# A graph network's third-layer weight product as seven block products, with the last normalisation statistics moved

**Trace summary.** How to read it: one execution, slowest core, us unless ns; L and a number is a source line. 1 busy time by engine, 2 the same in 40 slices (tenths; PEclk the granted TensorE clock), 3 DMA queues, 4 the chain that set the end, 5 groups by cost and what they waited for, 6 DMA issues and landing times.

```text
span 895.6 us, 15948 instructions
## 1 busy us (share of the span) xinstructions
PE 798.7 (89%) x5363; PEld 520.7 (58%) x5363; DVE 580.3 (65%) x3083; ACT 506.1 (57%) x958; POOL 338.6 (38%) x498
## 2 busy tenths in 40 slices
PE   3767888888999999998699898889899999999898
PEld 1443434744687456864458544666648748747646
DVE  3899898798889998999799977346700710700101
ACT  2676594576656665675466564684555454434531
POOL 3566212465556655567356575501400210200000
PEclk9999999899999999999899999999999999999999
DMA  8000000000000000000000000000000100100101
GB/s 359 11 1 1 0 0 1 1 1 1 1 1 1 0 2 1 1 1 1 0 1 1 1 1 1 0 1 2 3 1 2 49 1 1 49 2 1 49 1 47
DMA packets 3409, 13.49 MB, mean 15 GB/s; under 512 B 512, under 2 KB 512, under 8 KB 2688
## 3 DMA queue, kind: packets, MB, share of 16 engines
q1 hardware_dynamic: 3328, 12.48, 3.5%
HBM read 8.28 MB, written 4.19 MB: 14 GB/s over the span
## 4 chain that ended last, share of the span: by engine, by line
PE 53%; DVE 27%; ACT 8%; POOL 6%; issue 4%; DMA 0%; DVEq 0%; SPq 0%; ACTq 0%; POOLq 0%
PE PS L531 53%; POOL BIG L1224 4%; ACT BIG L1080 2%; DVE ST L1933 2%; DVE X L2148 2%; ACT T L992 2%; ACT T L1046 2%; ACT BIG L1104 1%; DVE stats L1888 1%; POOL sc L1164 1%; DVE Fq L1712 1%; ACT T L984 1%; DVE S L1451 1%; POOL H L1224 1%; DVE wcol L1448 1%
## 5 line engine op out<-in xcount | busy, mean ns | idle before, releaser
L531 PE MATMUL PS<-BIG,wts 128*128 128x512 f32 (+2 forms) x952 | 340.0, 499 | 11.1 <-ACT BIG L1080 5.3
L1224 POOL TENSOR_TENSOR BIG<-BIG 128x256 f32<-128x256 f32 (+2 forms) x226 | 216.2, 965 | 146.8 <-ACT BIG L1080 84.9
L531 PEld LDWEIGHTS PS<-BIG,wts 128*128 128x128 f32 x952 | 176.3, 192 | 133.0 <-issue 96.6
L1080 ACT ACTIVATE BIG<-PS,lbias 128x256 f32<-128x256 f32 (+2 forms) x312 | 162.0, 559 | 99.4 <-PE PS L531 97.4
L531 PE MATMUL PS<-H,wts 128*128 128x256 f32 (+2 forms) x312 | 111.0, 483 | 8.8 <-POOL H L1224 5.7
L984 ACT ACTIVATE BIG<-PS 128x1024 f32<-128x1024 f32 x64 | 64.8, 1023 | 87.6 <-PE PS L531 87.2
L2193 DVE COPY T<-PS 128x256 f32<-128x256 f32 x32 | 12.2, 419 | 137.0 <-PE PS L531 136.9
L531 PE MATMUL PS<-T,wts 128*128 128x512 f32 x192 | 97.1, 626 | 3.7 <-ACT T L984 3.2
L984 ACT ACTIVATE T<-PS 128x512 f32<-128x512 f32 (+1 forms) x96 | 48.3, 523 | 71.8 <-PE PS L531 71.8
L992 ACT ACTIVATE T<-X,shift,rstd 128x128 f32<-128x128 f32 x192 | 78.5, 482 | 10.2 <-POOL shift L1201 9.4
L531 PEld LDWEIGHTS PS<-H,wts 128*128 128x128 f32 x312 | 56.4, 192 | 43.4 <-issue 19.6
(11 more groups left out here) (336 smaller groups left out, 1236.5 us busy)
## 6 DMA issues: line engine op xcount, KB each, us to landing
X<-x_in SPq DMA_DIRECT2D x4, 1024.0 KB, 16.4
out<-X SPq DMA_DIRECT2D x16, 256.0 KB, 2.1
wts<-w_in SPq DMA_DIRECT2D x1, 3542.0 KB, 13.4
cst<-cst_in SPq DMA_DIRECT2D x1, 419.0 KB, 3.4
AA<-adj_in SPq DMA_DIRECT2D x2, 16.0 KB, 2.0
```

The costliest lines, as they stand in the source:

```text
L531: return nc.tensor.matmul(o, l, r, start=start, stop=stop)
L1080: nc.scalar.activation(LB[:, q, {"i": I_, "g": G_, "f": F_, "o": O_}[g], 0:n], PS[:, 3 * q + rank[q] % 3, 0:n], ACT.Tanh if g == "g" else ...
L1224: nc.gpsimd.tensor_tensor(out, a, b, op).then_inc(pool_set[q], 1)
```

**Timings so far.**

- time, median of 3 runs: 895.39 us (894.74 to 898.82)
- the profiled execution's own time: 897.53 us
- its span: 895.6 us
- TensorE matmuls busy: 798.7 us, 89%
- VectorE busy: 580.3 us, 65%
- ScalarE busy: 506.1 us, 57%
- GpSimd busy: 338.6 us, 38%
- chain that ended last, by engine: PE 53%, DVE 27%, ACT 8%, POOL 6%
- mean granted TensorE clock: 0.984

**Task.**

```python
def _L3_gnn_ref(x, adj, S, W1, W2, W3):          # S is adj
    def _slconv(x, adj, S, W):
        support = jnp.einsum('bnf,fh->bnh', x, W)
        weighting = adj * S
        return jnp.einsum('nm,bmh->bnh', weighting, support)
    h = jax.nn.relu(_slconv(x, adj, S, W1))      # 128 -> 256
    h = jax.nn.relu(_slconv(h, adj, S, W2))      # 256 -> 512
    return _slconv(h, adj, S, W3)                # 512 -> 128

h = relu(_layernorm(x)); x = x + _L0_gnn_ref(h, adj, ...)   # batch norms
h = relu(_layernorm(x)); x = x + _L1_gnn_ref(h, adj, ...)   # products, then LSTM windows of 1 to 4 nodes
h = relu(_layernorm(x)); x = x + _L2_gnn_ref(h, adj, ...)   # _, U = eigh(L_norm); out = U((U^T h W1 + b1)+ W2 + b2)
h = relu(_layernorm(x)); x = x + _L3_gnn_ref(h, adj, adj, ...)
```

**Modification.** There are two parts. In layer 3's second weight product each chunk's product is seen as a 2 by 2 block product (blocks of 128 by 256 of the weights, of 128 features by 256 tokens of the data) and made from seven block products in place of eight. GpSimd makes four sums of weight blocks once (`weights_summed`); VectorE makes four sums of data blocks per chunk (`data_sums`) and seven sums of products out of PSUM (`out_sums`); ScalarE copies the first product and applies the relu in place afterwards; the third weight product follows chunk by chunk (`last_product`) instead of behind all chunks. The layer normalisation statistics of the next groups are placed among these steps. In the interleaved stage the statistics of group 0 go from beside the factorisation in the second group's LSTM to behind it, ahead of group 1's; three places are shorter (48.5, 38.5 and 40.0 become 45.0, 38.0 and 37.0), and VectorE's LSTM rounds and the last norms begin one round earlier.

```diff
--- before.py
+++ after.py
@@ -146,6 +146,11 @@
 LNP3 = [n + "3" for n in LNP]
 
 
+PRODUCTS = ["p1", "p2", "p6", "p7", "p5", "p4", "p3"]
+DATA_SUMS = ["t1", "t3", "t2", "t4"]
+OUT_SUMS = ["c11", "u2", "u3", "c22", "u4", "c21", "c12"]
+
+
 def two_layers(before, start, ahead, middle, last):
 
 
@@ -166,18 +171,18 @@
 D_PE = two_layers(C_PE.end, of(0, "agg", "turn_h", "w1") + of(1, "agg") + of(0, "w2", "back") + of(1, "w1", "w2", "back")
                   + of(0, "mix1"),
                   lambda i: of(i + 2, "agg") + of(i, "mix3") + of(i + 2, "w1", "w2", "back") + of(i + 1, "mix1"),
-                  lambda i: of(i, "s1", "mix2", "s2a", "s2b", "s3"),
+                  lambda i: of(i, "s1", "mix2", *PRODUCTS, "s3"),
                   lambda i: of(i + 1, "mix1") * (i + 1 < ITER) + of(i, "mix3"))
 D_ACT = two_layers(C_ACT.end, of(0, "norm") + of(1, "norm") + of(0, "aggT", "hid") + of(1, "aggT", "hid")
                    + of(0, "norm3", "mix1T"),
                    lambda i: of(i + 1, "norm3") + of(i + 2, "aggT", "hid") + of(i + 1, "mix1T"),
-                   lambda i: of(i, "relu1", "mix2T", "relu2a") + of(i + 2, "norm") * (i + 2 < ITER) + of(i, "relu2b", "s3"),
+                   lambda i: of(i, "relu1", "mix2T", "p1") + of(i + 2, "norm") * (i + 2 < ITER) + of(i, "left", "right", "s3"),
                    lambda i: of(i + 1, "norm3", "mix1T") * (i + 1 < ITER))
 D_DVE = two_layers(C_DVE.end, of(0, "half", "add_h") + of(1, "half") + of(0, "o", "add", *LN3)
                    + of(1, "o", "add") + of(0, "half3"),
-                   lambda i: of(i + 2, *LN) + of(i + 1, *LN3) + of(i + 2, "half") + of(i, "add3") + of(i + 2, "o", "add")
+                   lambda i: of(i + 1, *LN3) + of(i + 2, "half") + of(i, "add3") + of(i + 2, "o", "add")
                    + of(i + 1, "half3"),
-                   lambda i: [],
+                   lambda i: of(i + 2, *LN) * (i + 2 < ITER) + of(i, *DATA_SUMS, *OUT_SUMS),
                    lambda i: of(i + 1, *LN3, "half3") * (i + 1 < ITER) + of(i, "add3"))
 A_POOL = Steps(BEGUN, WHOLE_LN)
 C_POOL = Order(A_POOL.end, [(0, n) for n in LNP + ["h"]])
@@ -199,9 +204,9 @@
 }
 NORMED = {(4, 0): (0, 1), (4, 1): (2, 3)}
 SCALED = {(0, 0): (0, 1), (0, 1): (2, 3)}
-ON_VECTOR = 7
-LAST_NORMED = {(7, 0): [(0, 0)], (7, 1): [(0, 1)], (8, 0): [(0, 2)], (8, 1): [(0, 3)],
-               (9, 0): [(1, 0)], (9, 1): [(1, 1)], (10, 0): [(1, 2)], (10, 1): [(1, 3)]}
+ON_VECTOR = 6
+LAST_NORMED = {(6, 0): [(0, 0)], (6, 1): [(0, 1)], (7, 0): [(0, 2)], (7, 1): [(0, 3)],
+               (8, 0): [(1, 0)], (8, 1): [(1, 1)], (9, 0): [(1, 2)], (9, 1): [(1, 3)]}
 DONE_BY = {"turn": "add", "turn_h": "add_h", "agg": "aggT", "g0": "relu0", "g1": "g1T", "agg2": "bias"}
 
 
@@ -253,8 +258,8 @@
 
 PACE = 3.6
 PACE_AV = 5.7
-PACE_GRID = [48.5, 38.5]
-PACE_TWIST = 40.0
+PACE_GRID = [45.0, 38.0]
+PACE_TWIST = 37.0
 PACE_SCAN = 14.0
 PACE_LAST = 8.0
 
@@ -274,8 +279,6 @@
 LN_STEP = 0.42
 
 NORM_BESIDE, NORM_LASTS, LAST_NORMS = 1.4, 20.0, 30.0
-
-NORM_0 = (0.4, 36.0)
 
 LEAD_IN = {"bn": (0.0, 0.75), "turn": (1.0, 0.75), "add": (2.0, 2.0), "shift": (5.4, 2.0), "norm": (5.6, 2.0),
            "agg": (7.4, 2.2), "aggT": (8.6, 2.3), "g0": (9.4, 2.4), "relu0": (10.5, 2.5), "g1": (11.3, 2.6),
@@ -369,6 +372,7 @@
 
 
         lnv = sb("lnv", [P, 3, NK * TPC])
+        WS = sb("WS", [P, 4, 2 * P])
         stats = sb("stats", [P, NK, TPC, 6])
         lnp = sb("lnp", [P, NK, 5, TPC])
         mv = sb("mv", [P, NK, TPC, 2])
@@ -397,6 +401,10 @@
         R1 = BIG[:, 0:4096].rearrange("p (k n) -> p k n", k=NK)
         A2 = BIG[:, 4096:8192].rearrange("p (k n) -> p k n", k=NK)
         R2 = BIG[:, 8192:16384].rearrange("p (k n) -> p k n", k=NK)
+
+        R4 = R2.rearrange("p k (c h n) -> p k c h n", c=4, h=2)
+        B4 = A2.rearrange("p k (b h n) -> p k b h n", b=2, h=2)
+        TD = R1.rearrange("p k (m n) -> p k m n", m=4)
 
         ld_cst, ld_w, ld_adj, st_out = sem("ld_cst"), sem("ld_w"), sem("ld_adj"), sem("st_out")
         ld_x = sems("ld_x", ITER)
...
@@ -470,6 +479,21 @@
 
         def graph_rows(g):
             return slice(g * NODES, (g + 1) * NODES)
+
+        def w2_block(r, c):
+
+            a = woff["l3w2"][0] + c * 512 + r * 256
+            return wts[:, a:a + 256]
+
+        def product_bank(k, name):
+
+            return (7 * k + max(k - 1, 0) + PRODUCTS.index(name)) % 8
+
+        S3_BANK = (6, 6, 6, 7)
+
+        def two_blocks(b):
+
+            return PS[:, b, :].rearrange("p (o n) -> p o n", o=2)
 
         def l2_side(i):
 
@@ -709,8 +733,6 @@
                 for j in range(1, ITER):
                     if (j, 1, "turn") in there and clock[0] < there.get((j, NK - 1, "turn"), clock[0]) + NORM_LASTS:
                         return NORM_BESIDE
-                    if j == 2 and (0, NK - 1, "turn_h") in there and clock[0] < there[0, NK - 1, "turn_h"] + NORM_0[1]:
-                        return NORM_0[0]
                 return 0.0
 
             def spend(us, i=None, k=None, name=None):
@@ -924,22 +946,82 @@
                 for k in range(NK):
                     pe.wait_ge(act_done[k], D_ACT.at(i, "relu1"))
                     nodes_of_hidden(k)
-                for half, before in ((0, "mix2T"), (1, "relu2a")):
-                    for k in range(NK):
-                        pe.wait_ge(act_done[k], D_ACT.at(i, before))
-                        for o in range(2):
-                            for c in range(2):
-                                j = mm(banks(k)[:, o, :],
-                                       W("l3w2")[:, c * 512 + (2 * half + o) * P:c * 512 + (2 * half + o + 1) * P],
-                                       A2[:, k, c * CH:(c + 1) * CH], start=(c == 0), stop=(c == 1))
-                        j.then_inc(pe_done[k], 1)
-                for k in range(NK):
-                    pe.wait_ge(act_done[k], D_ACT.at(i, "relu2b"))
+
+                def product_of(k, name, weights, data):
+                    for o in range(2):
+                        j = mm(two_blocks(product_bank(k, name))[:, o, :], weights[:, o * P:(o + 1) * P], data)
+                    j.then_inc(pe_done[k], 1)
+
+                def summed(k, name):
+                    pe.wait_ge(dve_done[k], D_DVE.at(i, name))
+
+                def strassen(k):
+                    b11, b12, b21, b22 = (B4[:, k, c, h, :] for c in range(2) for h in range(2))
+                    t1, t2, t3, t4 = (TD[:, k, m, :] for m in range(4))
+                    ws1, ws2, ws3, ws4 = (WS[:, m, :] for m in range(4))
+
+                    pe.wait_ge(act_done[k], D_ACT.at(i, "mix2T"))
+                    if k == 1:
+                        pe.wait_ge(act_done[3], D_ACT.at(i, "mix2T"))
+                    elif k > 1:
+                        pe.wait_ge(act_done[k - 1], D_ACT.at(i, "p1"))
+                    product_of(k, "p1", w2_block(0, 0), b11)
+
+                    if k == 1:
+                        pe.wait_ge(act_done[0], D_ACT.at(i, "p1"))
+                    elif k > 1:
+                        summed(k - 1, "c11")
+                    product_of(k, "p2", w2_block(0, 1), b21)
+
+                    summed(k, "t2")
+                    if k == 0:
+                        pe.wait_ge(act_done[1], D_ACT.at(i, "mix2T"))
+                    else:
+                        summed(k - 1, "c11" if k == 1 else "u2")
+                    product_of(k, "p6", ws2, t2)
+
+                    if k:
+                        summed(k - 1, "u2" if k == 1 else "u3")
+                    product_of(k, "p7", ws3, t3)
+
+                    if k == 0:
+                        pe.wait_ge(act_done[2], D_ACT.at(i, "mix2T"))
+                    else:
+                        summed(k - 1, "u3" if k == 1 else "u4")
+                    product_of(k, "p5", ws1, t1)
+
+                    summed(k, "t4")
+                    if k:
+                        summed(k - 1, "u4" if k == 1 else "c21")
+                    product_of(k, "p4", w2_block(1, 1), t4)
+
+                    if k == 0:
+                        pe.wait_ge(act_done[3], D_ACT.at(i, "mix2T"))
+                    else:
+                        summed(k - 1, "c21" if k == 1 else "c12")
+                    product_of(k, "p3", ws4, b22)
+
+                def last_product(k):
+                    pe.wait_ge(act_done[k], D_ACT.at(i, "right"))
+                    if 0 < k < 3:
+                        pe.wait_ge(act_done[k - 1], D_ACT.at(i, "s3"))
                     for t in range(TPC):
                         for c in range(4):
-                            j = mm(banks(k)[:, 1, t * P:(t + 1) * P], R2[:, k, c * CH + t * P:c * CH + (t + 1) * P],
+                            j = mm(PS[:, S3_BANK[k], t * P:(t + 1) * P], R2[:, k, c * CH + t * P:c * CH + (t + 1) * P],
                                    W("l3w3")[:, c * P:(c + 1) * P], start=(c == 0), stop=(c == 3))
                     j.then_inc(pe_done[k], 1)
+
+                if i == 0:
+                    pe.wait_ge(weight_sums, 4)
```

(139 more changed lines are left out.)

**Effect.** Faster: a run takes 1.5% less time than it did.

The changed kernel takes 883.13 us (median, 881.73 to 884.57) against 895.95 us before: the ratio is 0.9848, with a 95% interval of 0.9833 to 0.9862. The forecast was 879 us, range 869 to 888.

A forecast was written before the change was run, and what follows sets the result against it. TensorE was taken to bound layer three's second product. From 895.4 us, 11.5 us came off there (13.8 us saved, 2.3 us given back) and 5 us in the interleaved stage: 879 us, range 869 to 888.

The forecast's parts named there:

- 13.8 us for four groups: Layer three's second product: seven block products in place of eight remove 3.45 us of TensorE per group, all on the path.
- the 2.3 us: Layer three: given back because VectorE, with added sums and statistics, only nearly keeps pace with TensorE, leaving -11.5 us.
- The way to end slower that the prediction named: Layer three: VectorE reaches sums late, banks stay full, TensorE stalls some 5 us per group (+20 against -13.8); slower 0.04.
- the 5 us of the interleaved stage: Interleaved stage: moved statistics, two norms fewer in the last round and one round's products on VectorE together save 5 us.
- shortens VectorE's chain by about 6 us: Interleaved stage: the first group's 46 statistics instructions leave a stretch where VectorE is 93% busy, about 6 us of its chain.
- TensorE wins somewhat less: Interleaved stage: TensorE, 96% busy in that stretch, wins less than VectorE's about 6 us.
- two norms leave the last round: Interleaved stage: two norms of four tiles, at 482 ns a tile, leave the last recurrence round; part of the 5 us.
- a round on VectorE helps: Interleaved stage: one round's products move from GpSimd to the faster VectorE; part of the 5 us.
- The prediction's rival for a slower kernel: Late VectorE sums stall layer three; shorter places make TensorE wait 2 us for an unready grid: about 904 us; slower 0.04.

**Why the prediction was right, and where a step of it missed.**

**The main cause: an eighth of TensorE's columns in layer three's second weight product.** The kernel became 12.8 us faster because this product, in which TensorE is never idle, has seven block products in place of eight. The prediction took it at 27.6 us a group with eight products and 24.1 us with seven, all on the path, 13.8 us for four groups. Measured, the second and third product of a group went from 41.95 to 38.67 us, 13.2 us for four. With the seven block products and the closing stage's new order alone the kernel took 882.31 us against 896.62 us; with the first block product of each chunk made twice, so eight again and everything else as changed, it took 898.03 us. That the columns make the gain, and not the new order of the closing stage, is thereby shown.

**VectorE keeps pace, fully.** The prediction priced a sum of 512 elements on VectorE at 0.68 us and one of 256 at 0.4 us, and gave 2.3 us back because VectorE would nearly, not fully, keep pace. Measured are 687 ns and 420 ns, and VectorE was busy for 26.5 us of the 39 us in which TensorE was always busy. TensorE never waited for it, so the 2.3 us was a term too many: the closing stage gave 13.2 us and not 11.5 us. The way to end slower that the prediction named, VectorE late and 5 us of stalls per group at full banks, did not occur. The two misses have opposite signs: 1.7 us too little here and the 5 us below too much, so 883.13 us lies nearer to the 879 us than the second miss alone would put it.

**The step that failed is the 5 us of the interleaved stage.** The prediction said that moving the first group's statistics behind the factorisation shortens VectorE's chain by about 6 us, that TensorE wins somewhat less, that two norms leave the last round, and that a round on VectorE helps: 5 us in all. The first held: the factorisation cleared its last tiles at 559.24 us instead of 565.23 us. But this stage ends with the recurrence, which has its own chain, and layer 2's first product came at 605.04 us instead of 605.39 us. With the interleaved part alone the kernel took 897.15 us against 896.62 us, ratio 1.0001 (0.999 to 1.0012): nothing.

Where the 5 us went is seen from the starts of the recurrence's rounds, each read from ScalarE's first activation of its width, as here for the last rounds of the third group, before and after:

```profile
...
473.17 1.18 ACT L1080 ACTIVATE BIG<-PS,lbias 128x256 f32<-128x256 f32 x3
...
```

```profile
...
469.00 1.19 ACT L1162 ACTIVATE BIG<-PS,lbias 128x256 f32<-128x256 f32 x3
...
```

| starts of rounds, us | before | changed |
|---|---|---|
| last rounds of the third group | 473.2 | 469.0 |
| last group, first of 512 elements | 510.3 | 511.9 |
| last group, first of 336 | 550.6 | 549.9 |
| last group, first of 256 (the last four rounds) | 576.0 | 577.4 |
| layer 2's first product | 605.4 | 605.0 |

Of the 4.2 us at 469 us about 1.1 us is not the change's: a kernel whose interleaved stage was the one of before stood at 472.1 us there, with the same granted clock over 150 to 200 us as the changed kernel (0.97; 0.93 in the kernel before).

By 512 us 5.8 us were lost again. The factorisation's small products stand at fixed places in TensorE's queue, and TensorE waits there until VectorE is ready. At the shortened place of the second grid it waited 2.9 us. Behind that wait it got the lower of its two clock levels, 1.2 GHz (granted clock 0.51 over 478 to 480 us), and ten records took 4.09 us. The kernel with the interleaved part alone had the same wait and took 3.90 us for them. With the place 3 us later they took 2.32 us, at a granted clock of 1.00. The ten records in the changed kernel, and with the later place:

```profile
...
476.24 4.09 PE L555 MATMUL PS<-BIG,wts 128*128 128x256 f32 x10
...
```

```profile
...
472.39 2.32 PE L555 MATMUL PS<-BIG,wts 128*128 128x256 f32 x10
...
```

Wait and slow clock make 4.7 of the 5.8 us. The kernel before lost 2.4 us in the next stretch, at a place behind the twist (the place after the grid), and the changed kernel did not, so by the rounds of 336 elements it was 0.6 us ahead. Then it waited 2.0 us at the last place, and round 6, now on VectorE, stood behind the statistics of both groups. VectorE's timeline of the changed kernel there:

```profile
...
565.24 0.82 DVE L1983 TENSOR_TENSOR lnv<-lnv 128x16 f32<-128x16 f32 x1
566.10 0.17 DVE L1986 TENSOR_TENSOR lnv<-lnv 128x16 f32<-128x16 f32 x1
566.31 0.75 DVE L1989 SCALAR_TENSOR_TENSOR lnv<-lnv 128x16 f32<-128x16 f32 x1
...
567.72 0.83 DVE L1992 SCALAR_TENSOR_TENSOR lnv<-lnv 128x16 f32<-128x16 f32 x1
568.59 0.65 DVE L1995 TENSOR_SCALAR rstd<-lnv 128x16 f32<-128x16 f32 x1
569.27 1.40 DVE L2233 SCALAR_TENSOR_TENSOR shift<-mv,rstd 128x4 f32<-128x4 f32 x4
570.59 1.99 DVE L2288 TENSOR_TENSOR BIG<-BIG 128x336 f32<-128x336 f32 x3
...
```

VectorE's first recurrence product (line 2288) starts at 570.59 us, right behind the last statistics instruction, and the last four rounds began at 577.4 us instead of 576.0 us. The norms that left the last round gave back what this cost: 27.6 us against 29.4 us from there to layer 2.

Runs that take these waits away get time back. With only the second grid place 3 us later the kernel took 882.03 us, and TensorE waited at the next place instead (2.9 us at the twist). With all late places moved back it took 881.04 us, layer 2 beginning at 602.34 us. The wait at the last place was then gone, but from the rounds of 336 elements to the last four it still took 27.7 us (27.4 in the changed kernel, 25.4 before), because round 6 stood behind the statistics. With round 6 on GpSimd besides, it took 25.8 us there and the kernel 876.79 us, layer 2 beginning at 599.98 us. So about 5 us was there to be had in the stage, and the change's own places and round number kept it away.

Two things are not shown. That these 5 us are the worth of the moved statistics: some of the later places are later than in the kernel before, which had lost 2.4 us at a place itself, and later places with the statistics left where they were did not run. And what else is lost between the third group's last rounds and the last group's first: 37.1 us before, 42.9 us in the changed kernel, and still 39.7 us with all late places moved back.

The prediction's rival for a slower kernel was right in one half: it priced a grid that is not ready at 2 us of waiting, and 2.9 us was measured, with 1.8 us more for the clock behind it. That stood as an unlikely case and not in the sum.

**What to carry to other kernels.**

- Where one engine is busy without a gap and another stands idle in the same stretch, trading an eighth of the first one's columns for sums on the second can pay nearly to the full: 13.2 of 13.8 us here. The added work was 6.5 us a chunk, the bound engine had 6.0 us of block products and 3.6 us of third product a chunk to cover it, and most sums' results were asked for a chunk later. How much more VectorE could have taken was not measured.
- Work taken from an engine is worth what its chain is worth at the end of the stage, and not its length. Look for which chain ends last before booking it; here the factorisation ended 6 us earlier and nothing followed.
- When small products of one chain sit at fixed places in another chain's queue, a place that is too early stops the other chain, and here moving one place alone handed the wait to the next. Move the rest of the row with it. A wait can also cost clock: here 1.8 us on top of 2.9 us.

**What the hardware showed that was not expected.**

VectorE instructions on 16 elements a partition last 0.17 us or four to five times as long. In VectorE's rows above, from the changed kernel, those of 0.82, 0.75, 0.83 and 0.65 us end at 566.06, 567.06, 568.55 and 569.24 us. GpSimd's timeline of the same stretch:

```profile
...
564.28 2.75 POOL L1335 TENSOR_TENSOR BIG<-BIG 128x336 f32<-128x336 f32 x3 [1.56 <-ACT BIG L1162]
567.62 0.90 POOL L1335 TENSOR_TENSOR BIG<-BIG 128x336 f32<-128x336 f32 x1 [0.59 <-ACT BIG L1186]
568.48 0.73 POOL L1369 TENSOR_TENSOR WS<-wts 128x256 f32<-128x256 f32 x1
...
```

The three products of 2.75 us together, 0.92 us each, end near 565.2, 566.1 and 567.03 us, the next two instructions at 568.52 and 569.21 us. So the long VectorE instructions end within 0.05 us of the end of a GpSimd instruction, as if VectorE had stood until GpSimd was done. The Trainium skill, SBUF — State Buffer, "SBUF: two separate sides", states that the port pair which VectorE and GpSimd share is an exclusive lock held for the whole instruction, and that the one that comes second fully blocks; for a VectorE instruction with two inputs in SBUF this holds against a GpSimd instruction that reads SBUF. The trace agrees, with the durations above. The kernel with all late places moved back shows the same instructions without GpSimd, whose last one ends at 566.60 us:

```profile
...
565.85 0.75 POOL L1374 TENSOR_TENSOR WS<-wts,WS 128x256 f32<-128x256 f32 x1
```

```profile
...
567.70 0.18 DVE L1992 SCALAR_TENSOR_TENSOR lnv<-lnv 128x16 f32<-128x16 f32 x1
...
```

All seven VectorE instructions on 16 elements between 566.66 and 568.09 us took 0.17 or 0.18 us there, the one of line 1992 0.18 us in place of 0.83 us. So it is one more reason why statistics placed beside the recurrence's GpSimd products take longer.

A float32 matmul of 512 columns took two records of 0.43 us, 0.86 us at a granted clock of 1.00, four times 512 columns at 2.4 GHz. The Trainium skill, FP8 and Floating Point Precision, "TensorE Precision Notes", states that true float32 takes four passes through the array; the trace agrees. With 256 columns a record took 0.216 us, half as much, although a weight load of 190 ns stands ahead of every record and there are now 112 where there were 64. Halving the columns cost almost nothing: with eight block products 128 records of 256 columns took 27.74 us a group, against 27.57 us for 64 of 512.
